# A graph, attention and expert layer on one core: gather stage regrouped into passes of four groups, one sum moved into it from the tail

**Profiler page.** How to read it: one execution, slowest core, us unless ns; L and a number is a source line. 1 busy time by engine, 2 the same in 40 slices (tenths; PEclk the granted TensorE clock), 3 DMA queues, 4 the chain that set the end, 5 groups by cost and what they waited for, 6 DMA issues and landing times. The chain is left out here.

```text
span 4970.2 us, 105953 instructions
## 1 busy us (share of the span) xinstructions
PE 4241.5 (85%) x16332; PEld 2309.7 (46%) x16333; DVE 3783.1 (76%) x9505; ACT 3243.4 (65%) x10357; POOL 3341.9 (67%) x3494
## 2 busy tenths in 40 slices
PE   4888899878888888768888888888888888889898
PEld 3676555566666666522222222222222322236566
DVE  7666666778888888768888888888888888869223
ACT  5454343378888888457777777777777777767222
POOL 4777777777777777767777777777777777752500
PEclk9999999999999999979999999999999999999999
DMA  4444444444444444356667776767777777754000
GB/s 135 133 158 155 150 149 153 141 139 137 137 136 136 135 136 137 115 177 204 202 202 205 205 205 203 206 201 207 203 207 205 205 207 206 204 165 139 30 17 27
DMA packets 511293, 796.31 MB, mean 160 GB/s; under 512 B 167272, under 2 KB 283880, under 8 KB 510957
## 3 DMA queue, kind: packets, MB, share of 16 engines
q0 software_dynamic: 159744, 441.38, 26.4%
q1 hardware_dynamic: 351212, 351.88, 26.1%
HBM read 524.47 MB, written 268.45 MB: 160 GB/s over the span
## 5 line engine op out<-in xcount | busy, mean ns | idle before, releaser
L1265 POOL DMA_INDIRECT region_c<-y_d,scratch x1712 | 1668.9, 975 | 639.2 <-issue 426.2
L1430 PE MATMUL ring<-region_c,scratch 128*128 128x512 f32 x3424 | 1769.6, 641 | 311.0 <-DVE region_c L1343 307.8
L536 POOL DMA_INDIRECT sorted_d<-scratch x1616 | 1570.0, 972 | 550.7 <-issue 498.2
L1430 PEld LDWEIGHTS ring<-region_c,scratch 128*128 128x128 f32 x3424 | 599.4, 195 | 959.9 <-issue 959.9
L1042 PE MATMUL ring<-scratch 128*128 128x256 f32 x3232 | 880.6, 398 | 191.2 <-DVE scratch L627 104.9
L1373 ACT ACTIVATE bank<-region_c,scratch 128x64 f32<-128x64 f32 x3424 | 959.7, 303 | 31.5 <-DMA region_c<-y_d,scratch 30.9
L1382 ACT ACTIVATE acc<-ring x857 | 505.1, 589 | 570.0 <-PE ring L1430 312.7
L1042 PEld LDWEIGHTS ring<-scratch 128*128 128x128 f32 x3232 | 576.4, 192 | 445.5 <-DVE scratch L627 157.3
L1373 ACT ACTIVATE scratch<-region_c,scratch 128x64 f32<-128x64 f32 x1712 | 575.1, 336 | 0.0
L1306 DVE TENSOR_TENSOR region_c<-region_c,scratch 128x384 f32<-128x384 f32 x856 | 468.8, 548 | 0.0
L1320 DVE TENSOR_TENSOR region_c<-bank,scratch 128x384 f32<-128x384 f32 x856 | 468.7, 548 | 0.0
(11 more groups left out here) (307 smaller groups left out, 6427.6 us busy)
## 6 DMA issues: line engine op xcount, KB each, us to landing
scratch<-sorted_d SPq DMA_DIRECT2D x856, 262.0 KB
region_c<-y_d,scratch POOLq DMA_INDIRECT x1712
sorted_d<-scratch POOLq DMA_INDIRECT x1616
region_c<-conv_d SPq DMA_DIRECT2D x49, 384.0 KB
conv_d<-acc SPq DMA_DIRECT2D x72, 256.0 KB
scratch<-mix_d SPq DMA_DIRECT2D x98, 128.0 KB
scratch<-in_a_dram SPq DMA_DIRECT2D x101, 64.0 KB
y_d<-acc SPq DMA_DIRECT2D x49, 128.0 KB
```

What stands on the lines that cost most here:

```text
L536: pool.indirect_dma_start(e.sorted_d, bass.IndirectOffsetOnAxis(ap=idx[:, slot:slot + 1], axis=0), rows[:, slot], None).then_inc(put[slot] ...
L1265: pool.indirect_dma_start(y[k][:, t], None, e.y_d, bass.IndirectOffsetOnAxis(ap=pay[k][:, t, DST:DST + 1].bitcast(U32), axis=0)).then_inc( ...
L1430: mm = pe.matmul(e.ring[:, bass.ds(now, 512)], hot[k][:, t], msg[k][:, t], start=False, stop=(t % 2 == 1), skip_group_check=True)
```

**Timings so far.**

| what | value |
|---|---|
| median of three | 4965.39 us (4959.66 to 4965.74) |
| the profiled execution | 4972.04 us, span 4970.2 us |
| busy over the span | PE 85%, DVE 76%, ACT 65%, POOL 67% |
| 3500 to 4000 us, in the gather stage: busy | PE 437.80, DVE 416.33, POOL 365.27 us |
| 3500 to 4000 us: DMA share, traffic | 0.71, 206 GB/s |
| tail: `joined` (L1559) | 49 times, 23.9 us, mean 488 ns |

**Computes.**

```python
xn = _layernorm(x)
# gnn: one message per edge (206250 edges), summed over the edges of a node
es, ev = ys[dst], yv[dst]                       # gathered rows
m0a = wA * es * sh0
m0b = wD * einsum('eud,ed->eu', ev, sh1) * INV_SQRT3    # the dot product
m1a = wB[:, :, None] * es[:, :, None] * sh1[:, None, :]
m1b = wC[:, :, None] * ev * sh0[:, :, None]
ns = segment_sum(concat([m0a, m0b]), src);  nv = segment_sum(concat([m1a, m1b]), src)
...
x = x + gnn(xn, ...) + mix(xn, ...)             # x1; mix ends in fx = tanh(|ft|) * ft / |ft|
x = x + ffn(_layernorm(x), ...)
```

**Modification.**

- `ring_steps` loops over passes of four groups (one pass is one turn of the four buffer sets) where it looped over pairs of them. The mixer's tile is handled at the third and fourth group of a pass.
- After the 49 tiles one pass turns the norms into factors (`middle`), and 49 further passes load each mixer tile again together with the input tile, add them on VectorE, and store the sum (`join`). The tail loads that sum alone, and `joined` is gone from it.
- On VectorE `dot3` of the group before stands in front of `factor`, and the two halves of `sources` stand between `dot1`, `dot2` and `dot3`.
- On ScalarE the order is six copies, a bank copy, six copies, a bank copy, where it was a bank copy, twelve copies, a bank copy.
- GpSimd runs one `nop` for each group where it ran one before each of the four gathers.

```diff
-def ring_steps(eng, finish, *stages):
-
-    def step(it, end=None):
+def ring_steps(eng, finish, middle, join, *stages):
+
+    def step(it, hook, u):
         for k in range(TP):
             for f, lag in stages:
                 if k >= lag:
                     f(it, k - lag)
                 elif not isinstance(it, int) or it:
                     f(it - 1, k - lag + TP)
-            if end:
-                finish(end[0], end[1] + k)
-
-    def two(j, end):
-        for q in range(2):
-            step(2 * j + q, (j - 1, TP * q) if end else None)
-
-    step(0)
-    step(1)
-    two(1, True)
-    with eng.Fori(2, NT + 1) as j:
-        two(j, True)
-    finish(NT, 0)
-    with eng.Fori(NT + 1, NS // TP // 2) as j:
-        two(j, False)
-    if NS // TP % 2:
-        step(NS // TP - 1)
+            hook(u, k)
+
+    step(0, nothing, 0)
+    step(1, nothing, 0)
+    step(2, finish, 0)
+    with eng.Fori(1, NT) as u:
+        step(u + 2, finish, u)
+    step(NT + 2, middle, 0)
+    step(NT + 3, join, 0)
+    with eng.Fori(1, NT) as u:
+        step(u + (NT + 3), join, u)
+    with eng.Fori(2 * NT + 3, NS // TP) as it:
+        step(it, nothing, 0)
     for k in range(max(lag for _, lag in stages)):
         for f, lag in stages:
             if k < lag:
                 f(NS // TP - 1, k - lag + TP)
+
+
+def nothing(*_):
+    pass
...
             def finish(u, g):
-                if g == 0 and (not isinstance(u, int) or u):
+                if g == 2 and (not isinstance(u, int) or u):
                     sp.wait_ge(ft, u)
                     sp.dma_start(e.mix_d[bass.ds((u - 1) * P, P), :], mix_t).then_inc(ft_st, 16)
-                if g == 1:
+                if g == 3 and (not isinstance(u, int) or u < NT):
                     free(sp, ft_st, 16 * u)
                     free(sp, ft_sq, u)
                     sp.dma_start(mix_t, e.mix_d[bass.ds(u * P, P), :]).then_inc(ft_ld, 16)
 
-            ring_steps(sp, finish, (load, 0))
-            sp.wait_ge(ft_st, 16 * NT)
+            def middle(_, g):
+                finish(NT, g)
+
+            def join(u, g):
+                if g == 2 and (not isinstance(u, int) or u):
+                    sp.wait_ge(ft, u + NT)
+                    sp.dma_start(e.mix_d[bass.ds((u - 1) * P, P), :], mix_t).then_inc(ft_st, 16)
+                if g == 3 and (not isinstance(u, int) or u < NT):
+                    sp.wait_ge(ft_st, 16 * u + 16 * NT)
+                    sp.wait_ge(ft_sq, NT)
+                    sp.dma_start(mix_t, e.mix_d[bass.ds(u * P, P), :]).then_inc(ft_ld, 16)
+                    sp.dma_start(x_t, io["x"][bass.ds(u * P, P), :]).then_inc(ft_ld, 16)
+
+            ring_steps(sp, finish, middle, join, (load, 0))
+            join(NT, 2)
+            sp.wait_ge(ft_st, 2 * NT * 16)
...
+                pool.nop(nofuse=True)
                 for t in range(TP):
-                    pool.nop(nofuse=True)
                     pool.indirect_dma_start(y[k][:, t], None, e.y_d, bass.IndirectOffsetOnAxis(
...
-            def sources(it, k):
-                s = TP * it + k
-                dve.wait_ge(pay_ld[k], 32 * it + 32)
-                free(dve, summed, 2 * (s + 1 - TP))
-                for h in range(2):
-                    own_t = slice(2 * h, 2 * h + 2)
+            def sources(h):
+
+                own_t = slice(2 * h, 2 * h + 2)
+
+                def compare(it, k):
+                    s = TP * it + k
+                    if h == 0:
+                        dve.wait_ge(pay_ld[k], 32 * it + 32)
+                        free(dve, summed, 2 * (s + 1 - TP))
                     dve.scalar_tensor_tensor(out=hot[k][:, own_t],
                                              in0=lane_p.rearrange("p (o n) -> p o n", o=1).broadcast_to([P, 2, P]),
                                              scalar=col(lows, 2 * s + h),
                                              in1=pay[k][:, own_t, SRC:SRC + 1].broadcast_to([P, 2, P]),
                                              op0=ALU.add, op1=ALU.is_equal).then_inc(hot_rdy, 1)
+                return compare
...
+            def middle(_, g):
+                if g == 1:
+                    dve.wait_ge(gam_a, 2)
+                    link(dve.tensor_scalar(nf2, nf2, MIN_NORM, None, ALU.max))
+                    link(dve.reciprocal(dl, nf2))
+                if g == 3:
+                    dve.wait_ge(gam_a, 3)
+                    link(dve.tensor_scalar(th, th, MAXN, None, ALU.min))
+                    link(dve.tensor_tensor(dl, dl, th, ALU.mult))
+
+            def join(u, g):
+                if g == 2:
+                    dve.wait_ge(gam_v, 7)
+                    dve.wait_ge(ft_ld, 32 * u + (16 * NT + 32))
+                    dve.scalar_tensor_tensor(out=mix_t, in0=mix_t, scalar=col(dl, u), in1=x_t, op0=ALU.mult,
                                              op1=ALU.add).then_inc(ft, 1)
 
             dve.wait_ge(gam_a, 1)
@@ -1356,23 +1385,28 @@
             link(dve.tensor_scalar(o2, o2, MIN_NORM, None, ALU.max))
             link(dve.reciprocal(gam, o2))
             link(dve.tensor_scalar(gam, gam, ATANH_MAXN, 1.0, ALU.mult, ALU.min))
-            ring_steps(dve, finish, (dot1, 1), (sources, 0), (dot2, 1), (factor, 0), (dot3, 1), (vectors(0), 0),
+            ring_steps(dve, finish, middle, join, (dot1, 1), (sources(0), 0), (dot2, 1), (sources(1), 0), (dot3, 1), (factor, 0), (vectors(0), 0),
                        (raised(0), 0), (top, 0), (vectors(1), 0), (raised(1), 0))
...
-            def dot(it, k):
-                s = TP * it + k
-                act.wait_ge(pay_ld[k], 32 * it + 32)
-                free(act, own, 2 * (s - 1))
-                for t in range(TP):
-                    act.wait_ge(y_in[k][t], PUT + 16 * it + 16)
-                    for c, out in enumerate((ends[k][:, t, 0], mid[k][:, t], ends[k][:, t, 1])):
-                        last = act.activation(out, y[k][:, t, MUL * (c + 1):MUL * (c + 2)], ACT.Copy,
-                                              scale=pay[k][:, t, SH + 1 + c:SH + 2 + c])
-                last.then_inc(dot_rdy, 1)
+            def dots(h):
+
+                def scaled_copies(it, k):
+                    s = TP * it + k
+                    if h == 0:
+                        act.wait_ge(pay_ld[k], 32 * it + 32)
+                        free(act, own, 2 * (s - 1))
+                    for t in range(2 * h, 2 * h + 2):
+                        act.wait_ge(y_in[k][t], PUT + 16 * it + 16)
+                        for c, out in enumerate((ends[k][:, t, 0], mid[k][:, t], ends[k][:, t, 1])):
+                            last = act.activation(out, y[k][:, t, MUL * (c + 1):MUL * (c + 2)], ACT.Copy,
+                                                  scale=pay[k][:, t, SH + 1 + c:SH + 2 + c])
+                    if h == 1:
+                        last.then_inc(dot_rdy, 1)
+                return scaled_copies
...
+            def middle(_, g):
+                if g == 0:
+                    act.wait_ge(ft_sq, NT)
+                    act.activation(nf2, nf2, ACT.Sqrt).then_inc(gam_a, 1)
+                if g == 2:
+                    act.wait_ge(gam_v, 4)
+                    act.activation(th, nf2, ACT.Tanh).then_inc(gam_a, 1)
+
             act.activation(o2, o2, ACT.Sqrt).then_inc(gam_a, 1)
-            ring_steps(act, finish, (older, 1), (dot, 0), (newer, 1))
+            ring_steps(act, finish, middle, nothing, (dots(0), 0), (older, 1), (dots(1), 0), (newer, 1))
...
-                sp.dma_start(raw(e, i), io["x"][i * P:(i + 1) * P, :]).then_inc(x_ld[i % NX], 16)
-                sp.dma_start(mixed[:, i % NX], e.mix_d[i * P:(i + 1) * P, :]).then_inc(x_ld[i % NX], 16)
+                sp.dma_start(raw(e, i), e.mix_d[i * P:(i + 1) * P, :]).then_inc(x_ld[i % NX], 16)
...
-            def joined(i):
-                dve.wait_ge(x_ld[i % NX], X0 + 32 * (i // NX + 1))
-                dve.scalar_tensor_tensor(out=raw(e, i), in0=mixed[:, i % NX], scalar=col(dl, i), in1=raw(e, i),
-                                         op0=ALU.mult, op1=ALU.add).then_inc(xm, 1)
-
...
-            tile_steps_unrolled((node, 2), (added, 5), (joined, 4), (inverse, 4), (moments, 7), (stats, 6), (spread, 8), (normed, 9))
+            tile_steps_unrolled((node, 2), (added, 5), (inverse, 4), (moments, 7), (stats, 6), (spread, 8), (normed, 9))
```

More of the change, by code:

```diff
@@ L1209, in phase_gather @@
     io = e.io
-    mix_t, bres = ar.take(D), ar.take(D)
+    mix_t, x_t, bres = ar.take(D), ar.take(D), ar.take(D)
     junk = ar.take(D // 2).bitcast(BF16)
-    nf2, o2, gam = (e.stat[:, k] for k in (3, 9, 10))
+    nf2, o2, gam, dl, th = (e.stat[:, k] for k in (3, 9, 10, 6, 7))
     ft_ld, ft, ft_sq, ft_st, gam_v, gam_a = (S(n) for n in (
-        "mix_ld", "mix_scaled", "mix_square", "mix_restored", "gam_vec", "gam_act"))
-    def nothing(*_):
-        pass
+        "mix_ld", "mix_changed", "mix_square", "mix_restored", "gam_vec", "gam_act"))
     def blocks(k):
@@ L1262, in gather @@
```

(34 more changed lines are left out.)

**After the run.** New time over old: 0.9767, so faster.

The changed kernel takes 4849.26 us (median of four, 4846.49 to 4850.18); the kernel before, run beside it, took 4965.57 us. The ratio is 0.9767, 95% interval 0.975 to 0.9784: faster by 116 us.

The account below looks back on a forecast made before the run. The prediction took a loop of latency to bound the gather stage, with GpSimd the next limit. It summed 4965 - 107 + 10 - 12 + 5 to about 4861 us and predicted 4865 us, range 4795 to 4940.

Parts of the forecast that it names:

- The step of 5.38 to 5.13 us a group: Gather stage: each of 428 groups was to take 5.13 us in place of 5.38, 107 us less.
- The loop of latency: Gather stage: 14.75 us from buffer release to `factor`; three groups take at least 15.5 us; `dot3` in front allows 4.8 a group.
- Loops turn twice as often, some 5 us more: Loops of the kernel: shorter passes mean twice as many turns, costing some 5 us more.
- GpSimd as the next limit: Gather stage: gathers of 0.97 us with gaps of 0.30 us then bound a group at about 5.0 us.
- slow TensorE windows: Gather stage: these and late transfers were to stay, so 5.13 us a group was taken.
- ScalarE's copies ahead of its bank copy shorten the waits of `dot1`: Gather stage: copies ahead of the bank copy should shorten VectorE's 0.32 us a group of waiting for ScalarE.
- The sum moved out of the tail: 49 sums at 0.49 us on VectorE plus transfers: 10 us more in the gather stage, 12 us less in the tail.

**Why the prediction held in time and failed in its cause.**

The forecast was 4865 us (4795 to 4940) and the time is 4849.26 us. The step of 5.38 to 5.13 us a group was met (5.375 to 5.13). The reason given for it was not the main one, and two sizes in it missed and cancelled, so that the number is in part luck.

**The main cause.** The kernel got faster by 116 us, 99 of them in the gather stage, because two waits there fell together and left GpSimd's gathers as the only limit. GpSimd waited 99 us of 1900 in the kernel before, beyond the gap of 0.30 us behind every gather; in the changed kernel it waits 12. The first wait comes from a stall of ScalarE of about 5 us at each jump back of a loop of eight groups, while code was fetched again: 1.80 MB in 1900 us, 0.06 MB after. Passes of four groups alone take it away and give 59 us. The second is the wait of `dot3` behind the gathered rows, which holds back the load of the next buffer. With `dot3` ahead alone the kernel gained 5 us; beside short passes it is worth 45 us. Some 40 us thus belong to neither part alone. With `dot3` ahead and the stall still there, GpSimd waited as long as before, 106 us, but nearly all of it once in each pass of eight groups: the small waits between the stalls went from 29 to 9 us, and those of once a pass grew from 70 to 97 us.

With both parts and nothing else of the change the kernel gained 112 us on a chip whose gathers are shorter (960 ns for 974). By the stages of the traces they give all of the gather stage's gain and nothing of the 17 us in the tail.

The Trainium skill, page "Runtime: NRT & Kernel Launch", section "Instruction fetch mechanics", says that an engine holds only a small stretch of instructions, fetched in order, and that a taken branch to code outside it has to wait for a DMA. This case's traces agree: the gap (4.3 to 6.0 us in the kernel before) stands in front of the first instruction of the body, moves with it when the order changes, and comes with traffic on the instruction queue. With the changed kernel's loops doubled to eight groups both came back in the loop where ScalarE also handles the mixer's tiles (gaps of 2.4 to 4.2 us, 40 KB a turn, 5.51 us a group) and in the loop without them neither did (5.13 us a group). The page gives such stalls as one reason why kernels prefer full unrolling where possible. Full unrolling leaves no jump; a loop unrolled half way keeps it, and here eight groups in a turn in place of four cost 59 us of 4968.

**The loop of latency: right, but credited with all.** The prediction read that a buffer's load, the four gathers and `factor` hold three groups to 15.5 us, 5.17 a group, and took the kernel's 5.38 for that loop. With the stall gone and `dot3` still behind, a group took 5.21 us: the loop was sized well, though GpSimd's own 5.10 us lie so close below it that this is no sharp test. The 0.17 us between 5.38 and 5.21 was the stall, and the prediction never asked why 5.38 was more than 5.17. This is the step that failed in the mechanism: the 107 us that it gave to `dot3` ahead measured 5 us alone and 45 us beside short passes.

**"Loops turn twice as often, some 5 us more": the wrong sign.** The term rested on no row, and short passes alone measured 59 us less: it was off by 64 us, and they are the larger part of the gain. The evidence was in the profile of the kernel before, as 301 packets on the instruction queue, and in waits of `dot1` of 0.32 us a group on average that were really 86 waits of up to 3.6 us.

**GpSimd as the next limit: right, its size short by 0.1 us.** Four gathers of 0.974 us with a gap of 0.30 us are 5.10 us, not 5.0, and that is the measured 5.13 but for 0.03. The prediction went from 5.0 to 5.13 because slow TensorE windows would stay. They did not: the granted clock of the stretch rose from 0.96 to 1.00. Two misses of 0.1 us a group, some 40 us in the sum, cancelled. The right idea in it is that GpSimd's own time ends the gain, by whatever part the waits in front of it are removed. The dropped nops bought nothing: the gap between two gathers is 0.30 us with a nop in it and 0.30 us without.

**ScalarE's copies ahead of its bank copy shorten the waits of `dot1`: wrong.** With the old order of copies the changed kernel took 4850.15 us against 4849.26; those waits went with the stall, from 114.4 to 3.5 us with short passes alone.

**The sum moved out of the tail: near.** 12 us less were forecast for the tail and 10 more for the gather stage. The tail is 16.7 us shorter, as it was bound by VectorE and is now bound by TensorE. TensorE's transposes of two tiles in the tail of the kernel after:

```profile
4391.38 0.66 PE L1713 MATMUL ring<-ident,acc 128*128 128x128 f32 x4
...
4393.60 0.66 PE L1713 MATMUL ring<-ident,acc 128*128 128x128 f32 x4
```

That is 2.22 us a tile; before it was 2.54 us. In the gather stage the forecast 10 us do not show: with the sum moved in, GpSimd waits 12 us in 1900, and with only short passes and `dot3` ahead it waits 14 us. The gather stage with the sum is 21.9 us longer than the one of that kernel, and 23.8 us of longer gathers on its chip account for it. A run of the moved sum alone was not made.

**What stays open.** How much of the first limit is the stall itself and how much the slow TensorE window behind it was not separated: no run has one without the other. Which engines fetched the code isn't shown either, as the instruction queue's row names none; it is 40 to 41 KB a turn in both kernels that stall, and only ScalarE has gaps of 3 us and more in front of its instructions that are marked "issue" (the rows of TensorE's weight loads have them too, but these run ahead of its matmuls and show up to 2.5 us in the changed kernel as well). How long a body may be before it is fetched again was not measured: eight groups without the mixer's tiles stayed, eight groups with one or two tiles did not.

**What to carry to other kernels.**

- When a steady stage is slower than its tightest loop or its fullest engine explains, look for a rare, long wait before believing an average: compare "longest" and "times" in the table of waits with the period of the program's own loops.
- Look at the instruction queue's bytes. A few tens of KB in each turn of a loop (here 40) are a sign that its body doesn't stay loaded, and a shorter body is worth a run.
- For the engine nearest to its limit, take its smallest gap times the number of its instructions from its idle time. What is left is true waiting. Here that was 99 us of 1900 for GpSimd before and 12 us after, and so it said how far the gain could go.
- Two waits on one chain hide each other: undoing one in the new kernel gave 45 us, making it alone in the old one 5 us. Run both directions before giving a part its price.

**What the runs showed of the hardware that had not been expected.**

- Where a loop's body is fetched again, ScalarE stands still for 4.3 to 6.0 us at each jump back in the kernel before and 2.4 to 4.2 us in the changed one with its loops doubled. TensorE loses its higher clock behind that: after a gap of 2.91 us four matmuls of 128x512 took 3.77 us in place of 1.98, at a granted clock of 0.50.
- A nop of GpSimd between two indirect DMAs costs nothing that can be seen: the gap is 0.30 us with and without it.
- The indirect DMA took 974 ns on GpSimd in the runs on one chip and 960 to 964 ns in those on another, and the kernel before ran 4968.06 and 4956.26 us beside them. A kernel that GpSimd's gathers bound carries all of that difference (23.8 us over 1712 gathers), so kernels should be compared on the same chip.
